# The first keys and queries of cross-attention, made in the tail of self-attention

### Which function is being tuned?

```python
x = x + window_attention(layernorm(x))          # 16 heads of 32, windows of 64 rows
x = x + cross_attention(layernorm(x), ctx)      # ctx: 32 x 375 x 256; 16 query heads, 8 key heads of 128
x = x + experts(layernorm(x))                   # 8 experts, one for each row
# cross_attention:
q = hidden @ Wq          # 512 -> 16 * 128
k = ctx @ Wk             # 256 -> 8 * 128
v = ctx @ Wv
o = softmax(q @ k.T / sqrt(128)) @ v
out = o @ Wo
```

### Which lines change?

The head of cross-attention keeps only the first values. Two new kinds of fills in the tail of self-attention make the rest: C is a block of keys, D a block of queries. Their outputs `kT` and `qT` are given addresses that are fixed ahead of both stages, where self-attention's own queries and keys (`qa`, `qb`, `kd`) lie. The early loads start with one more weight in step 1, and the splits move: keys' weights and rows behind step 2 of the last turn, all query weights behind step 3.

```diff
-    TAIL = [[("O", 0), ("A", 0), ("M", 0)], [("O", 1), ("M", 1)], [("M", 2)]]
+    G, H = kT.shape[2], qT.shape[2]
+    TAIL = [[("O", 0)] + [("C", g) for g in range(G)] + [("A", 0), ("M", 0), ("D", 0)],
+            [("O", 1), ("D", 1), ("D", 2), ("M", 1)],
+            [("D", 3), ("M", 2)] + [("D", h) for h in range(4, H)]]
...
-    HALVED = "KQVWANM"
+    HALVED = "KQVWANMCD"
...
+        LAST_LOADS = {1: EARLY[0:3], 2: EARLY[3:6], 3: EARLY[6:]}
+        LAST_SPLITS = {2: EARLY[0:2], 3: EARLY[2:6]}
...
-                            load_early(EARLY[0:2])
-                        if last and s > 1:
-                            load_early(EARLY[2 * s - 2:2 * s] if s + 1 < TB else EARLY[4:])
+                        if last and s in LAST_LOADS:
+                            load_early(LAST_LOADS[s])
...
+                if kind == "C":
+                    return [(b[:, 0:SE], kT[:, HI, n, :], kT[:, LO, n, :], None)]
+                if kind == "D":
+                    return [(b[:, 0:TB * T], qT[:, HI, n, :], qT[:, LO, n, :], None)]
...
-                turn_of(Turn(TURNS - 1))
-                high_early(EARLY[0:2])
+                for s, fs in enumerate(LAST):
+                    step(Turn(TURNS - 1), s, fs, "TS")
+                    high_early(LAST_SPLITS.get(s, []))
                 for s, fs in enumerate(TAIL):
                     step(Turn(TURNS), s, fs, "T" if s == 0 else "")
-                    high_early(EARLY[2:4] if s == 0 else EARLY[4:] if s == 1 else [])
+                    high_early(EARLY[6:] if s == 1 else [])
...
+                    elif kind == "C":
+                        if n == 0:
+                            pe.wait_ge(early_lo, EARLY.index("wk") + 1)
+                            pe.wait_ge(ctx_lo, TB * TURNS - 1)
+                        last = product(out[:, 0:SE], [(first["wk"][:, a, c, n * P:(n + 1) * P], ctxT[:, 0, b_, c, :])
+                                                      for c in range(CC) for a, b_ in PASSES])
+                    elif kind == "D":
+                        for c in range(KC):
+                            if n == 0:
+                                pe.wait_ge(early_lo, EARLY.index(f"wq{c}") + 1)
+                            for a, b_ in PASSES:
+                                last = pe.matmul(out[:, 0:TB * T], first["wq"][:, a, c, n * P:(n + 1) * P],
+                                                 first["xT"][:, b_, c, :], start=c == 0 and (a, b_) == PASSES[0],
+                                                 stop=c == KC - 1 and (a, b_) == PASSES[-1])
...
-    HEAD = [("K", 0, g) for g in range(G)] + [("Q", 0, h) for h in range(H)] + [("V", 0, 0)]
+    HEAD = [("V", 0, 0)]
...
-                    sp.wait_ge(fill_ready, until(("Q", quad - 1, H - 1)))
+                    if quad > 1:
+                        sp.wait_ge(fill_ready, until(("Q", quad - 1, H - 1)))
...
+            D, G, QUAD = 128, 4, 4
+            qT = nc.alloc_sbuf_tensor_at("x_qT", [D, 2, 2 * G, QUAD * T], F32R, offset=nc.sbuf_base)
+            kT = nc.alloc_sbuf_tensor_at("x_kT", [D, 2, G, SE], F32R, offset=nc.sbuf_base + 16 * G * QUAD * T)
```

More of the change, by code:

```diff
@@ L119, in window_attention @@
 def window_attention(nc, B, T, x, Wq, bq, Wk, bk, Wv, bv, Wo, bo, x1, h2T, blanks, rest, next_weights, ctx, ctxs,
-                     ctxn, craw, ctxT, space, first):
+                     ctxn, craw, ctxT, space, first, qT, kT):
     C = x.shape[2]
@@ L200, in window_attention @@
         assert ends[-1] <= space + SPACE
+        qa = sb("qa", [P, 2, KC, TB, T], F32R)
+        qb = sb("qb", [P, 2, KC, TB, T], F32R)
+        kd = sb("kd", [P, 2, TB, 2, 4 * WIN], F32R)
         wo = sb("wo", [P, 2, KC, C], F32R)
@@ L207, in window_attention @@
         h2 = sb("h2", [P, 2, C])
-        qa = sb("qa", [P, 2, KC, TB, T], F32R)
-        qb = sb("qb", [P, 2, KC, TB, T], F32R)
-        kd = sb("kd", [P, 2, TB, 2, 4 * WIN], F32R)
         vt = sb("vt", [WIN, 2, TB, 2, WIN])
@@ L866, in _ @@
                     turn_of(Turn(1, j))
-                turn_of(Turn(TURNS - 1))
-                low_early(EARLY[0:2])
+                for s, fs in enumerate(LAST):
+                    step(Turn(TURNS - 1), s, fs, "TS")
+                    low_early(LAST_SPLITS.get(s, []))
                 for s, fs in enumerate(TAIL):
                     step(Turn(TURNS), s, fs, "T" if s == 0 else "")
-                    low_early(EARLY[2:4] if s == 0 else EARLY[4:] if s == 1 else [])
+                    low_early(EARLY[6:] if s == 1 else [])
             @block.tensor
@@ L1023, in cross_inputs, with cross_attention @@
     return tensors, at
-def cross_attention(nc, B, T, S, h2T, ctxs, ctxT, space, first, mask, Wq, Wk, Wv, Wo, wg, base, mid, result, room, sums, last_sum, kept, W, W_in, experts):
+def cross_attention(nc, B, T, S, h2T, ctxs, ctxT, space, first, qT, kT, mask, Wq, Wk, Wv, Wo, wg, base, mid, result, room, sums, last_sum, kept, W, W_in, experts):
     D = 128
@@ L1180, in placed @@
             return nc.alloc_sbuf_tensor_at(f"x_{name}", shape, dt, offset=ends[-2])
+        sb("head", [P, 2 * H * T4 + 2 * G * SE])
         mrow = [placed("mrow0", [T, SE]), sb("mrow1", [T, SE])]
@@ L1193, in cross_attention @@
         assert C + TILES * E + KC * E <= room.shape[1]
-        kT = sb("kT", [P, 2, G, SE], F32R)
         v = sb("v", [P, 2, VRING, G * D], F32R)
-        qT = sb("qT", [P, 2, H, T4], F32R)
         oT = sb("oT", [P, 2, H, RING], F32R)
@@ L1722, in scores @@
                     b, g = divmod(i, G)
-                    pe.wait_ge(fill_done, halved(("K", b, g)))
+                    if b:
+                        pe.wait_ge(fill_done, halved(("K", b, g)))
                     t = b % QUAD * T
@@ L1726, in scores @@
                         n = 2 * i + h
-                        if b % QUAD == 0:
+                        if b and b % QUAD == 0:
                             pe.wait_ge(fill_done, halved(("Q", b // QUAD, 2 * g + h)))
@@ L2177, in decoder_block @@
             first = cross_inputs(nc, space, C, CC, T)
+            D, G, QUAD = 128, 4, 4
+            qT = nc.alloc_sbuf_tensor_at("x_qT", [D, 2, 2 * G, QUAD * T], F32R, offset=nc.sbuf_base)
+            kT = nc.alloc_sbuf_tensor_at("x_kT", [D, 2, G, SE], F32R, offset=nc.sbuf_base + 16 * G * QUAD * T)
             window_attention(nc, B, T, x, attn_Wq, attn_bq, attn_Wk, attn_bk, attn_Wv, attn_bv, attn_Wo, attn_bo, x1, h2T,
                              x2r[N:], out[N:], (xattn_Wq, xattn_Wk, xattn_Wv), ctx_1024, ctxs, ctxn, craw, ctxT,
-                             space, first)
+                             space, first, qT, kT)
             last_sum = nc.alloc_sbuf_tensor_at("last_sum", [P, C + 3], F32, offset=space - 16 * CC * SE)
@@ L2185, in decoder_block @@
             assert C // P * E * C * 4 == SPACE
-            cross_attention(nc, B, T, S, h2T, ctxs, ctxT, space, first, mask, xattn_Wq, xattn_Wk, xattn_Wv, xattn_Wo, ffn_wg, x1, x1_half, x2r, room, sums, last_sum, kept,
+            cross_attention(nc, B, T, S, h2T, ctxs, ctxT, space, first, qT, kT, mask, xattn_Wq, xattn_Wk, xattn_Wv, xattn_Wo, ffn_wg, x1, x1_half, x2r, room, sums, last_sum, kept,
                             ffn_W, W_in, experts)
```

### What does the profiler show before the change?

One profiled execution on the slowest core, in us unless ns is written; L12 is line 12 of the kernel. 1 busy time (PEld: TensorE's weight loads), 2 busy tenths in 40 slices (PEclk: granted clock), 3 DMA queues, 4 the chain that ended last, 5 costly groups with the idle time before them and its releaser, 6 DMA issues. The chain is left out here.

```text
span 2532.5 us, 45792 instructions
## 1 busy us (share of the span) xinstructions
PE 2426.6 (96%) x14893; PEld 2209.0 (87%) x14893; DVE 1681.7 (66%) x4774; ACT 1303.8 (51%) x3307; POOL 1168.7 (46%) x1561
## 2 busy tenths in 40 slices
PE   6999999799999999999999989999999999999898
PEld 5898888689998998999898979999999999999686
DVE  6777877475666657575656666665757575757676
ACT  5777776354544545454545454454545454545511
POOL 4767777243434435343433344443435343535254
PEclk9999999899999999999999999999999999999899
DMA  4454556211211112121122121111112121112343
GB/s 116 158 171 145 174 164 233 94 35 57 60 50 48 58 43 71 38 63 54 39 91 76 54 69 58 43 54 39 58 46 68 37 64 42 55 62 103 125 143 121
DMA packets 101476, 207.69 MB, mean 82 GB/s; under 512 B 20048, under 2 KB 49456, under 8 KB 101152
## 3 DMA queue, kind: packets, MB, share of 16 engines
q1 hardware_dynamic: 95680, 186.78, 23.2%
q0 software_dynamic: 5600, 18.41, 2.2%
HBM read 139.83 MB, written 65.32 MB: 81 GB/s over the span
## 5 line engine op out<-in xcount | busy, mean ns | idle before, releaser
L1400 POOL TENSOR_SCALAR x_probs<-x_probs,x_inv 112x376 f32<-112x376 f32 x512 | 633.4, 1246 | 190.8 <-DVE x_inv L1600 190.8
L1394 POOL TENSOR_SCALAR x_bias<-x_top 112x1 f32<-112x1 f32 x512 | 123.6, 241 | 906.4 <-DVE x_top L1572 906.1
L1456 ACT ACTIVATE x_probs<-x_probs,x_bias 112x376 f32<-112x376 f32 x512 | 308.5, 603 | 420.9 <-POOL x_bias L1394 420.9
L1715 PE MATMUL x_ps_r<-x_wo,x_oT 128*128 128x512 f32 x1344 | 344.8, 392 | 1.4 <-DVE x_wo L1498 1.4
L1701 PE MATMUL x_ps_f<-x_xT,x_wq 128*128 128x448 f32 x1536 | 339.2, 370 | 2.5 <-DVE x_v L1543 1.9
L1661 PEld LDWEIGHTS x_ps_o<-x_pT,x_v 128*128 128x128 f32 (+1 forms) x2304 | 294.4, 191 | 33.9 <-DVE x_pT L1579 15.5
L1661 PE MATMUL x_ps_s<-x_kT,x_qT 128*112 128x376 f32 x1536 | 313.4, 339 | 4.1 <-DVE x_top L1572 4.1
L1661 PE MATMUL x_ps_f<-ctxT,x_wk 128*128 128x376 f32 x1536 | 307.4, 336 | 8.0 <-POOL x_ident L45 5.7
L1661 PE MATMUL x_ps_f<-x_wv,ctxT 128*128 128x512 f32 (+1 forms) x1152 | 304.7, 402 | 4.7 <-DVE x_kT L1543 4.6
L1661 PE MATMUL x_ps_o<-x_pT,x_v 128*128 128x224 f32 (+1 forms) x2304 | 299.1, 274 | 10.6 <-DVE x_pT L1579 10.6
L1701 PEld LDWEIGHTS x_ps_f<-x_xT,x_wq 128*128 128x128 f32 x1536 | 280.6, 188 | 30.4 <-DVE x_v L1543 8.7
(11 more groups left out here) (228 smaller groups left out, 3943.6 us busy)
## 6 DMA issues: line engine op xcount, KB each, us to landing
ctxT<-ctxs SPq DMA_DIRECT2D x62, 752.0 KB, 4.5
ctxs<-ctxT SPq DMA_DIRECT2D x32, 752.0 KB, 5.2
x_xT<-h2T SPq DMA_DIRECT2D x15, 896.0 KB, 4.9
room<-in_ctx_dram SPq DMA_DIRECT2D x32, 256.0 KB
experts<-in_L_ffn_W_dram SPq DMA_DIRECT2D x32, 256.0 KB, 4.4
w_xa<-in_x_dram SPq DMA_DIRECT2D x32, 224.0 KB, 4.8
w_xr<-in_x_dram SPq DMA_DIRECT2D x32, 224.0 KB, 4.4
x<-w_xr SPq DMA_DIRECT2D x32, 224.0 KB, 5.1
```

The source lines that it names most:

```text
L1394: pool.tensor_scalar(bias[:, m:m + 1], top[:, m:m + 1], -0.1 * NEG, -SCALE, ALU.max, ALU.mult) \
L1400: pool.tensor_scalar(probs[0:T, m, 0:SE], probs[0:T, m, 0:SE], inv[:, m:m + 1], None, ALU.mult).then_inc(normed, 1)
L1456: act.activation(probs[0:T, m, 0:SE], probs[0:T, m, 0:SE], ACT.Exp, bias=bias[:, m:m + 1], scale=SCALE, accum_out=total[:, m:m + 1]).then_ ...
L1715: last = pe.matmul(ps_r[:], oT[:, a, h, slot:slot + P], wo[:, b_, h, :], start=h == 0 and (a, b_) == PASSES[0], stop=h == H - 1 and (a, b_ ...
```

### What were the times without the change?

| what | value |
|---|---|
| time, median of 3 runs | 2533.36 us (2530.43 to 2534.04) |
| profiled execution, its own time | 2534.25 us |
| its span in the trace | 2532.5 us |
| TensorE matmuls (PE) busy | 2426.6 us, 96% |
| VectorE (DVE) busy | 1681.7 us, 66% |
| ScalarE (ACT) busy | 1303.8 us, 51% |
| GpSimd (POOL) busy | 1168.7 us, 46% |

### Did it help?

Run time stayed within half a per cent, down by 0.34%.

| what | before | changed |
|---|---|---|
| time, median (7 runs each) | 2533.36 us (2530.43 to 2534.55) | 2524.58 us (2522.54 to 2525.38) |
| ratio | | 0.9966, 95% interval 0.9954 to 0.9977 |
| span of the profiled execution | 2532.5 us | 2522.9 us |
| PE busy | 2426.6 us | 2425.0 us |

The kernel is faster by 8.8 us by the medians; the interval of the ratio allows 5.8 to 11.7 us. TensorE does the same 14,893 matmuls, and its busy time hardly moves (1.6 us less); most of what goes is idle time.

What follows compares the result with a forecast made beforehand. TensorE was taken to bound the kernel almost everywhere except the seam. 430 + 14.9 + 25.8 = 470.7 us, plus 3, put values 13.3 us earlier; less 2.5 us of waits, about 11 us gained: 2522.4 us, between 2518.0 and 2528.0.

Steps and rivals of the forecast that it cites:

- TensorE is busy for only 14.9 of the 30 us ahead of the first keys: Between 430 and 460 us, at the seam from self-attention to cross-attention, TensorE is busy 14.9 of 30 us; moved matmuls fill holes.
- The moved work keeps its size and nothing is removed: Four key blocks (6.22 us) and eight query blocks (19.62 us) move ahead of the seam; TensorE still does these 25.8 us.
- The last eviction and the stage change: Behind the tail, ahead of the first values: bounded by 5.72 us with a final store, taken as 3 us, an estimate.
- The waits that the earlier splits bring: In self-attention's last steps: softmax starts some 3 us later behind a 5.55 us subtraction, TensorE absorbs part; 2.5 us subtracted.
- The slower case: Moved queries at half clock throughout: their 19.62 us double, values start near 496 us, kernel about 2542 us; chance of slower 0.03.
- Nothing is given back behind the seam: Behind the first values cross-attention runs on as before, so the gain of about 11 us stays.

### Why the prediction came out right, and which term was mis-sized

The main cause of the outcome: 25.8 us of matmuls, which had stood alone behind the stage change, now run where TensorE was idle ahead of it. With the loads, splits and addresses of the change kept and only these matmuls put back, the kernel took 2535.67 us, 3.1 us more than the 2532.55 us of the kernel before timed beside it; with them moved it takes 2524.58 us, 8.8 us less than the 2533.36 us timed beside that. So the move is worth 11 to 12 us, and what had to be moved for it costs about 3 where it stands alone.

Point by point, with the forecast of 2522.4 us (2518 to 2528) and the measured 2524.58 us:

- TensorE is busy for only 14.9 of the 30 us ahead of the first keys, and the rest can be filled: right. It waited 16.65 us in the tail and at the stage change of the kernel before.
- The moved work keeps its size and nothing is removed: right. Keys and queries took 25.07 us of TensorE in the tail for 25.84 us behind it.
- The last eviction and the stage change cost 3 us where they had cost 5.72: right, 3.12 us. Putting the same matmuls behind all other work of the tail gains just this part, 2529.56 us for 2532.55; the larger part needs them inside the tail.
- The waits that the earlier splits bring were put at 2.5 us: this is the term that was mis-sized. TensorE waited 6.33 us in the new tail. The price was taken from the subtraction for the first rows, 5.55 us before, but in its new place that one took only 2.01 us. The larger cost was in the four query weights: the forecast named their splits and gave them no price. In the kernel before, two pairs had taken 2.36 us each; together ahead of the tail's first residual they took 8.79 us, one of them 5.26 us, and TensorE waited 3.49 us for that residual's PSUM bank. Another 1.22 us is a wait behind a copy that stood for a store, which took 9.1 us to land for 6.8 where weights were loaded a step earlier; with the matmuls moved but loads and splits as before the store took 6.7 us and that wait was not there. The delay that the forecast did price, of the last step behind the splits of the keys' weights and the rows, came to three short waits, 1.44 us together, which are not there either with loads and splits as before. With the four subtractions replaced by zeros the kernel took 2519.57 us, 5 us less (3.9 us when each is counted from the kernel before timed beside it).
- The slower case, queries at half clock throughout: it did not come. The clock fell to 0.50 behind the 3.49 us wait, but for some 3 us only, and it was back at 1.00 while the first query block ran; the queries took 20.52 us for 19.62, and 20.40 us in the kernel with the zeros, whose clock stayed at 1.00 there. Against the kernel before, the clock gave something back that the forecast had not counted: the same work cost 2.3 us less busy time, as the tail before had run down to 0.50. That, by luck, made up for over half of the mis-sized waits (6.33 - 2.5 = 3.8 us).
- Nothing is given back behind the seam: right. From the first values to the same place one batch later (the second block of 120 rows of values) it took 32.64 us before and 32.57 us in the changed kernel.

The sum in the traces: 16.65 us of waits before, less 3.12 at the seam, less 6.33 in the tail, is 7.2 us; with 2.3 us from the clock that makes 9.5 us, for 8.8 us by the medians.

Why four subtractions took 8.79 us when the two pairs before had taken 2.36 us each: they read two operands from SBUF while GpSimd did its own SBUF work, and by the rows it counts what GpSimd was doing when each began. The first three took 1.33, 1.21 and 1.21 us; there GpSimd's operations on one column were the longer ones, 1.08 and 1.33 us. The fourth began at 440.84 us, while such an operation ran (440.38 to 441.05 us); three more followed it up to 445.03 us without a gap, and the subtraction ended at 446.10 us, 1.07 us behind the last of them. With VectorE only writing zeros there, four times 0.91 us, GpSimd's two operations took 0.22 and 0.57 us, and VectorE was not stretched. With two subtractions moved, one that began while GpSimd was in such a chain took 3.93 us and ended 1.09 us behind it. The 5.55 us of the first rows' subtraction before read the same way: it began while GpSimd ran, and ended 1.89 us behind the chain. In the changed kernel it began with GpSimd idle and took 2.01 us, and GpSimd's next two operations took 3.36 us where they otherwise took 2.25 us. That the reads beside GpSimd are the cause is shown by the zeros; that the order decides who waits is read from the rows, and no run changed GpSimd's order alone. The Trainium skill, page "SBUF — State Buffer", section "Who interferes with whom", says that a VectorE instruction with two inputs in SBUF contends with a GpSimd instruction that reads SBUF, and that this contention is an exclusive lock. The traces agree: in each of these meetings one of the two took about its usual time and the other waited.

### What carries over to other kernels?

When the next stage's first matmuls are moved into the idle time at the end of a stage, add up what has to come earlier for them (loads, splits, evictions), and ask on whose queue it now stands and ahead of what: here that cost some 3 of the 11 to 12 us by itself, and the four subtractions alone 4 to 5 us in the changed kernel. Price such an instruction by what runs beside it at its new place, above all by what GpSimd is running when it begins, not by its length at the old one; the same subtraction took 5.55 us in one place and 2.01 us in the other. A hole in TensorE can cost the wait and then a lower clock behind it: in the traces 3.5 us of waiting cost 5.8 us here.

### What did the runs show of the hardware?

A row's length on VectorE held time in which it was blocked: subtractions of 128x1024 took 1.21 to 1.33 us where GpSimd was the one that waited, and 3.93 and 5.26 us where they met a chain of GpSimd operations, and the profile calls all of it busy. So some 4 us (5.26 less 1.2, an estimate) of VectorE's 9.38 busy us between 440 and 450 us were waiting that no list of waits shows. A subtraction that waited did not come next when GpSimd's operation ended: in the slow cases told above it waited until the last of several operations without a gap had ended.

After the same 3.12 us of idle at the stage change the clock did not do the same in each kernel. With the low parts at zero it was at 0.50 from the first full microsecond of the values on, and they took 2.93 us; in the changed kernel it fell one microsecond into them (2.19 us). With keys and queries behind the tail the values still took 1.67 us, and the clock fell to 0.50 only behind them, from 485 to 487 us. With two of the subtractions moved behind the residual it stayed at 1.00 (1.66 us). An equal gap did not bring an equal fall of the clock; why was not tried.
